# Adding the experts' rows into DRAM with accumulating indirect transfers, in a four-layer block with a routed feed-forward layer

**Trace summary.** The page is one execution under the profiler, slowest core; times in us unless marked ns, Lnnn a source line. Parts: engine busy times, 40 slices in busy tenths (PEclk is TensorE's granted clock), DMA queues, the critical chain, the costliest instruction groups (busy, mean ns, idle before and its releaser), DMA issues. The chain is left out here.

```text
span 2151.6 us, 38307 instructions
## 1 busy us (share of the span) xinstructions
PE 1036.0 (48%) x13626; PEld 825.0 (38%) x13626; DVE 1103.8 (51%) x2942; ACT 639.5 (30%) x1363; POOL 791.4 (37%) x1008
## 2 busy tenths in 40 slices
PE   5588802510056773234332000799994045224998
PEld 4466602410045552233231000699983022112676
DVE  5477758789522222877885000011110576786786
ACT  4356501420001110122120000455552012102998
POOL 4365558068000001433522776000002657552333
PEclk8667755965555555655665555899997577567999
DMA  8423397771365444220001222677773111000011
GB/s 240 143 102 112 118 177 133 149 151 29 77 128 140 130 106 126 65 78 20 7 13 39 72 73 66 185 217 222 221 218 100 31 29 39 21 19 10 16 30 35
DMA packets 332869, 209.32 MB, mean 97 GB/s; under 512 B 143025, under 2 KB 299954, under 8 KB 332594
## 3 DMA queue, kind: packets, MB, share of 16 engines
q1 hardware_dynamic: 302978, 179.65, 31.4%
q0 software_dynamic: 8192, 16.79, 2.7%
q10 hardware_dynamic: 21552, 10.98, 2.2%
HBM read 133.04 MB, written 74.32 MB: 96 GB/s over the span
## 5 line engine op out<-in xcount | busy, mean ns | idle before, releaser
L1286 DVE TENSOR_TENSOR ex_ys<-ex_yp,ex_pack 128x256 f32<-128x256 f32 x71 | 30.2, 425 | 433.1 <-PE ex_yp L1336 433.1
L1403 POOL DMA_INDIRECT gl_yk<-scratch_ys,gl_sl x128 | 129.2, 1010 | 40.7 <-issue 37.1
L1145 POOL DMA_INDIRECT scratch_xs<-rt_rows,rt_sl x128 | 123.1, 962 | 50.1 <-issue 36.0
L1336 PEld LDWEIGHTS ex_yp<-ex_pack,ex_hT 128*128 128x128 f32 x1136 | 137.8, 192 | 3.6
L1336 PE MATMUL ex_yp<-ex_pack,ex_hT 128*128 128x128 f32 x1136 | 138.1, 275 | 0.0
L1326 PE MATMUL ex_hp<-ex_xT,ex_pack 128*128 128x256 f32 x568 | 136.7, 384 | 0.0
L1295 ACT ACTIVATE ex_xT<-ex_xp,ex_cols 128x256 f32<-128x256 f32 x71 | 40.1, 565 | 300.6 <-PE ex_xp L1319 300.6
L1303 ACT ACTIVATE ex_hT<-ex_hp,ex_pack 128x256 f32<-128x256 f32 x284 | 119.3, 471 | 25.0 <-PE ex_hp L1326 23.4
L1319 PE MATMUL ex_xp<-ident,ex_xin 128*128 128x128 f32 x142 | 29.0, 287 | 202.8 <-DMA ex_xin<-scratch_xs 202.7
L1524 PE MATMUL gl_main<-ident,gl_h 128*128 128x128 f32 x64 | 17.6, 434 | 221.6 <-DVE gl_h L102 221.6
L669 PE MATMUL fi_F<-fi_toep,fi_vst 128*128 128x192 f32 x256 | 51.5, 349 | 122.1 <-DVEq L608 90.7
(11 more groups left out here) (276 smaller groups left out, 3238.6 us busy)
## 6 DMA issues: line engine op xcount, KB each, us to landing
ex_pack<-in_pack SPq DMA_DIRECT2D x71, 578.0 KB, 3.8
fi_toep<-in_fir_pad SPq DMA_DIRECT2D x32, 384.0 KB, 3.6
scratch_xs<-di_zrow SPq DMA_DIRECT2D x1, 9088.0 KB, 33.8
ex_xin<-scratch_xs SPq DMA_DIRECT2D x71, 128.0 KB, 2.4
scratch_ys<-ex_ys SPq DMA_DIRECT2D x71, 128.0 KB, 2.2
fi_vwin<-scratch_v SPq DMA_DIRECT2D x16, 512.0 KB, 10.8
scratch_v<-di_vt SPq DMA_DIRECT2D x16, 256.0 KB, 2.4
scratch_k<-di_kt SPq DMA_DIRECT2D x16, 256.0 KB, 2.5
```

The costliest lines, as they stand in the source:

```text
L1145: pool.indirect_dma_start(out=scr["xs"], out_offset=bass.IndirectOffsetOnAxis(ap=sl[u][:, k, t:t + 1], axis=0), in_=rows[u][:, t, :], in_o ...
L1336: ins = pe.matmul(y_ps[i % 2][:, s * D:(s + 1) * D], hT[i % 2][:, f, s * P:(s + 1) * P], down_of(i, f), start=(f == 0), stop=(f == FC - 1))
L1403: pool.indirect_dma_start(out=yk[m][u][:, n, t, :], out_offset=None, in_=scr["ys"], in_offset=bass.IndirectOffsetOnAxis(ap=sl[m][u][:, n, ...
```

**Old kernel.**

| | before |
|---|---|
| median of the runs | 2156.78 us (2154.2 to 2156.84) |
| profiled execution / span | 2153.47 / 2151.6 us |
| busy PE, DVE, ACT, POOL | 1036.0, 1103.8, 639.5, 791.4 us |
| 1240 to 1375 us (scatters, start of the experts) | POOL busy 76.70 us |
| 1380 to 1640 us (experts) | PE busy 248.78 of 260 us, granted clock 1.00, DMA share 0.71, POOL 0.00 |
| 1700 to 1740 us (gate loop) | DVE busy 26.71 of 40 us, POOL 31.56, PE 22.68, granted clock 0.69 |
| expert weights, rows in, results out (to landing) | 3.8, 2.4, 2.2 us |

**Computes.**

```python
def _L0_ffn_ref(x, g1, be1, mix_w, mix_b, g2, be2, router_w, w1, b1, w2, b2):
    n = layer_norm(x, g1, be1)
    x = x + n + (n @ mix_w + mix_b)
    res = x                                           # "x2" in the kernel
    flat = layer_norm(x, g2, be2).reshape(-1, D)      # 8192 tokens x 128
    probs = softmax(flat @ router_w)
    topw, topi = top_k(probs, 2)
    combine = sum(one_hot(topi, 8) * topw[..., None], axis=1)
    h = silu(einsum('td,edf->tef', flat, w1) + b1)    # 512 wide
    y = einsum('tef,efd->ted', h, w2) + b2
    out = einsum('te,ted->td', combine, y)
    return res + out.reshape(B, S, D)

x = x + layernorm(L0_attn(layernorm(x)))
x = x + layernorm(_L0_ffn_ref(layernorm(x), ...))
x = x + layernorm(L1_attn(layernorm(x)))              # q, k, v, a, g; y = scan(sigmoid(a), k*v)
x = x + layernorm(L1_ffn(layernorm(x)))
```

**Modification.** A row of `xs` is now 130 elements wide: 128 of the token, then the token's number and its gate. It is laid in SBUF twice per sequence, once for each of the two experts, before the scatter; VectorE writes the two last columns. Unused slots of `xs` hold zeros and the number of one of 256 spare rows. At the start of the routing stage SyncE stores `x2` to a new DRAM tensor `f`. In the expert stage VectorE adds the bias and, in a second instruction, multiplies by the gates; GpSimd copies the token numbers to integers and adds the tile's two blocks of 128 rows into `f` with two indirect transfers that add. Before a tile's two transfers it waits until those of all tiles before it have landed. The gate loop loads `f` by plain transfers on SyncE, two groups deep, and the gathers and the gated sums are gone. The rings in the expert stage go from 4 to 6 input tiles and from 2 to 3 output tiles.

```diff
--- before.py
+++ after.py
...
         zrow = sb("zrow", [P, D])
+        prow, spare = sb("prow", [P, TR // P, XW]), sb("spare", [P, TR // P], I32)
         st, mv, rstd = two("st", [P, TPS, 6]), two("mv", [P, TPS, 2]), two("rstd", [P, TPS])
...
         STORES = 6 * 2
-        CONSTS = 7 + 2 * CPT + 1 + H
+        CONSTS = 10 + 2 * CPT + 1 + H
         SS = 128
...
-            sp.wait_ge(consts, 1)
-            sp.dma_start(scr["xs"].rearrange("(p a) d -> p a d", p=P), zrow[:, :].unsqueeze(1).to_broadcast([P, NTL * TR // P, D])).then_inc(zst, 16)
+            sp.wait_ge(consts, 10)
+            for n in range(TR // P):
+                sp.dma_start(scr["xs"].rearrange("(a s p) d -> s p a d", p=P, s=TR // P)[n], prow[:, n:n + 1, :].to_broadcast([P, NTL, XW])).then_inc(zst, 16)
+                sp.dma_start(scr["f"][(NT + n) * P:(NT + n + 1) * P, :], zrow[:, :]).then_inc(zst, 16)
...
             sp.wait_ge(stored, 16 * STORES * (PAIRS + 1))
-            sp.wait_ge(zst, 16 * (BATCH + 1))
+            sp.wait_ge(zst, 16 * (BATCH + 2 * TR // P))
...
                 const(pool.memset(dst[:, :], value))
+            const(pool.memset(prow[:, :, :], 0.0))
+            const(pool.iota(spare[:, :], pattern=[[P, TR // P]], base=NT * P, channel_multiplier=1))
+            const(pool.tensor_copy(prow[:, :, D], spare[:, :]))
             const(pool.affine_select(out=ident[:, :], in_=ident[:, :], compare_op=ALU.not_equal, fill=1.0,
...
 PACK = 2 * FF + D + FC
+XW = D + 2
 I32 = mybir.dt.int32
...
         slots = sb("slots", [P, TOPK, NT])
-        rows = [sb(f"rows{u}", [P, TPS, D]) for u in range(2)]
+        rows = [[sb(f"rows{u}{k}", [P, TPS, XW]) for k in range(TOPK)] for u in range(2)]
+        toki, tok = sb("toki", [P, NT], I32), sb("tok", [P, NT])
         sl = [sb(f"sl{u}", [P, TOPK, TPS], I32) for u in range(2)]
...
         rows_in, sent, staged = [sem("rows_in0"), sem("rows_in1")], [sem("sent0"), sem("sent1")], sem("staged")
-        freed, pool_waits, weights_in = sem("freed"), sem("pool_waits"), sem("weights_in")
+        freed, pool_waits, weights_in, marked, f_out = sem("freed"), sem("pool_waits"), sem("weights_in"), sem("marked"), sem("f_out")
         block = ctx.enter_context(nc.Block())
...
                 sp.sem_inc(freed, 1)
+            sp.dma_start(scr["f"][0:NT * P, :].rearrange("(t p) d -> p t d", p=P), res["x2"][:, :, :]).then_inc(f_out, 16)
             with sp.Fori(0, BATCH // 2) as i:
...
                     sp.wait_ge(freed, 2 * i + u + 1)
-                    sp.dma_start(flat(rows[u][:, :, :]), scr["c1"][bass.ds(2 * i + u, 1), :, :].rearrange("a p n -> (a p) n")).then_inc(rows_in[u], 16)
+                    for k in range(TOPK):
+                        sp.dma_start(rows[u][k][:, :, 0:D], scr["c1"][bass.ds(2 * i + u, 1), :, :].rearrange("a p (t d) -> (a p) t d", t=TPS)).then_inc(rows_in[u], 16)
+            sp.wait_ge(f_out, 16)
...
             const(pool.iota(ioti[:, :], pattern=[[1, NTL]], base=0, channel_multiplier=0))
+            const(pool.iota(toki[:, :], pattern=[[P, NT]], base=0, channel_multiplier=1))
             pool.wait_ge(slots_ready, 1)
...
                 pool.wait_ge(staged, b + 1)
-                wait_apart(pool, rows_in[u], 16 * (m + 1), pool_waits)
+                wait_apart(pool, rows_in[u], 16 * TOPK * (m + 1), pool_waits)
+                wait_apart(pool, marked, TOPK * (b + 1), pool_waits)
                 for k in range(TOPK):
...
                         pool.indirect_dma_start(out=scr["xs"], out_offset=bass.IndirectOffsetOnAxis(ap=sl[u][:, k, t:t + 1], axis=0),
-                                                in_=rows[u][:, t, :], in_offset=None).then_inc(sent[u], 16)
+                                                in_=rows[u][k][:, t, :], in_offset=None).then_inc(sent[u], 16)
...
         def _(dve):
-            dve.wait_ge(consts, 4)
+            dve.wait_ge(consts, 5)
             link = Chain(dve, own)
...
             link(dve.tensor_copy(iot[:, :], ioti[:, :]))
+            link(dve.tensor_copy(tok[:, :], toki[:, :]))
             link(dve.reduce_max(m1[:, :], R[:, :, :], axis=AX.X))
...
+            for b in range(BATCH):
+                t = slice(b * TPS, (b + 1) * TPS)
+                if b >= 2:
+                    dve.wait_ge(freed, b + 1)
+                for k in range(TOPK):
+                    dve.tensor_copy(rows[b % 2][k][:, :, D], tok[:, t])
+                    dve.tensor_copy(rows[b % 2][k][:, :, D + 1], res["gate"][:, k, t]).then_inc(marked, 1)
+
...
         SUB = TR // P
-        RX, RW = 4, 4
+        RX, RW, RY = 6, 4, 3
         cols = res["ex_cols"]
-        xin = [sb(f"xin{u}", [P, SUB, D]) for u in range(RX)]
+        xin = [sb(f"xin{u}", [P, SUB, XW]) for u in range(RX)]
+        to = [sb(f"to{u}", [P, SUB], I32) for u in range(RY)]
         pack = [sb(f"pack{u}", [P, PACK]) for u in range(RW)]
...
         hT = [sb(f"hT{u}", [P, FC, TR]) for u in range(2)]
-        ys = [sb(f"ys{u}", [P, SUB, D]) for u in range(2)]
+        yb = [sb(f"yb{u}", [P, SUB, D]) for u in range(2)]
+        ys = [sb(f"ys{u}", [P, SUB, D]) for u in range(RY)]
         x_ps = [pb(f"xp{u}", [P, 512]) for u in range(2)]
...
         rows_in, pack_in = [sem(f"rows_in{u}") for u in range(RX)], [sem(f"pack_in{u}") for u in range(RW)]
-        out_done = [sem("out_done0"), sem("out_done1")]
+        out_done, staged, biased = sem("out_done"), sem("staged"), sem("biased")
         block = ctx.enter_context(nc.Block())
         ident, tile_e = res["ident"], res["tile_e"]
-        xs, yr = (scr[n].rearrange("(i s p) d -> i p s d", p=P, s=SUB) for n in ("xs", "ys"))
+        xs = scr["xs"].rearrange("(i s p) d -> i p s d", p=P, s=SUB)
         up_of = lambda i, f: pack[i % RW][:, f * P:(f + 1) * P]
...
-            for j in range(RX):
+            for j in range(RW):
                 rows(j)
                 weights(j)
+            for j in range(RW, RX):
+                rows(j)
             for i in range(NTL):
-                sp.wait_ge(ys_ready, i + 1)
-                sp.dma_start(yr[i], ys[i % 2][:, :, :]).then_inc(out_done[i % 2], 16)
+                if i + RW < NTL:
+                    sp.wait_ge(biased, i + 1)
+                    weights(i + RW)
                 if i + RX < NTL:
-                    sp.wait_ge(xt_done, i + 1)
+                    sp.wait_ge(ys_ready, i + 1)
+                    sp.wait_ge(staged, i + 1)
                     rows(i + RX)
-                    sp.wait_ge(y_done, i + 1)
-                    weights(i + RW)
-            for u in range(2):
-                sp.wait_ge(out_done[u], 16 * ((NTL - u + 1) // 2))
+
+        @block.gpsimd
+        def _(pool):
+            for i in range(NTL):
+                pool.wait_ge(rows_in[i % RX], 16 * (i // RX + 1))
+                if i >= RY:
+                    pool.wait_ge(out_done, 16 * SUB * (i - RY + 1))
+                pool.tensor_copy(to[i % RY][:, :], xin[i % RX][:, :, D]).then_inc(staged, 1)
+                pool.wait_ge(staged, i + 1)
+                pool.wait_ge(ys_ready, i + 1)
+                if i:
+                    pool.wait_ge(out_done, 16 * SUB * i)
+                for s in range(SUB):
+                    pool.indirect_dma_start(out=scr["f"], out_offset=bass.IndirectOffsetOnAxis(ap=to[i % RY][:, s:s + 1], axis=0),
+                                            in_=ys[i % RY][:, s, :], in_offset=None, compute_op=ALU.add).then_inc(out_done, 16)
+            pool.wait_ge(out_done, 16 * SUB * NTL)
...
                 dve.wait_ge(y_done, i + 1)
-                if i >= 2:
-                    dve.wait_ge(out_done[i % 2], 16 * (i // 2))
-                dve.tensor_tensor(ys[i % 2][:, :, :], y_ps[i % 2][:, 0:SUB * D].rearrange("p (s d) -> p s d", s=SUB),
-                                  b2_of(i).unsqueeze(1).to_broadcast([P, SUB, D]), ALU.add).then_inc(ys_ready, 1)
+                dve.tensor_tensor(yb[i % 2][:, :, :], y_ps[i % 2][:, 0:SUB * D].rearrange("p (s d) -> p s d", s=SUB),
+                                  b2_of(i).unsqueeze(1).to_broadcast([P, SUB, D]), ALU.add).then_inc(biased, 1)
+                if i >= RY:
+                    dve.wait_ge(out_done, 16 * SUB * (i - RY + 1))
+                dve.wait_ge(biased, i + 1)
+                dve.tensor_tensor(ys[i % RY][:, :, :], yb[i % 2][:, :, :], xin[i % RX][:, :, D + 1:D + 2].to_broadcast([P, SUB, D]), ALU.mult).then_inc(ys_ready, 1)
...
                 for s in range(SUB):
-                    ins = pe.transpose(x_ps[j % 2][:, s * P:(s + 1) * P], xin[j % RX][:, s, :], ident[:, :])
+                    ins = pe.transpose(x_ps[j % 2][:, s * P:(s + 1) * P], xin[j % RX][:, s, 0:D], ident[:, :])
                 ins.then_inc(xt_done, 1)
...
                 if i >= 2:
-                    pe.wait_ge(ys_ready, i - 1)
+                    pe.wait_ge(biased, i - 1)
                 for s in range(SUB):
...
         st, mv, rstd = each("st", [P, TPS, 6]), each("mv", [P, TPS, 2]), each("rstd", [P, TPS])
```

(73 more changed lines are left out.)

**Effect.** New time over old: 1.0409, so slower.

The changed kernel takes 2245.84 us (2238.72 to 2247.27, four runs) against 2156.78 us (2154.2 to 2156.84, four runs as well). The ratio is 1.0409, with a 95% interval of 1.0386 to 1.0433: 4.1% slower.

What follows compares the result with a forecast made beforehand. The prediction took TensorE to bound the expert stage before the change and the chain of adding transfers after it. From 2157 us, minus 84 (gate loop), plus 82 (expert stage), 7 (clock) and 8 (routing): 2170 us, range 2100 to 2245 us.

Steps and rivals of the forecast that it cites:

- The chain: Expert stage: each tile's additions wait for the previous tile's; 0.82 + 1.28 + 2.2 us, 4.3 us a turn if adding is free.
- the price of adding: Expert stage: estimated 0.9 us more a turn because the destination is read too, so 5.2 us a tile, 82 us lost.
- The comparison: Expert stage before the change: about 287 us for 71 tiles, 4.04 us each, against which the new turn was priced.
- The allowance of 7 us for a falling clock: Expert stage: TensorE idles a fifth of the time, so its clock may fall below 1.00; 7 us lost.
- The gate loop: Gate loop as a whole: 45 us at its start, 26 us of gated sums, 13 us of norm waits; 84 us gained.
- The start: Gate loop, first group: with plain loads VectorE's statistics can start near 1650 us instead of 1694.7 us; 45 us gained.
- The lost gated sums of the later groups: Gate loop, three later groups: 32 gated sums fewer each, at 4.29 us for 16; 26 us gained.
- The waits for GpSimd's powers: Gate loop: GpSimd, freed of gathers, answers the norms sooner; one wait read at 5.73 us, 13 us counted over the loop.
- Routing: Routing: twice as many row loads, extra columns and the wait for VectorE's last routing results; about 8 us lost.

**Why the prediction had the right direction and the wrong size.**

**The main cause.** In the expert stage each tile's two adding transfers wait until those of the tile before have landed, and that chain takes 5.98 us a tile (median), where the stage used to take 3.86 us. This made the stage 171 us longer (286.7 to 457.7 us), more than the 106 us that the gate loop gave back. With all additions kept, but even and odd tiles added into different tensors so that a tile waits only for the one two before, the turn was 3.90 us, the stage 301.5 us, and the kernel took 2081 us against 2149 us for the kernel before on that chip. With the waits kept and the additions made plain writes, the turn was 4.30 us and the kernel took 2119 us. Either the overlap or the cheaper transfer turns the result round in time; but both kernels ran once, and neither forms the full sum (the first leaves out the odd tiles' part, the second keeps only the last row written). Late results were not the cause: in every turn of the changed kernel the rows to be added were ready 5.3 us or more before their transfer.

**The chain was named rightly.** The prediction built the turn from the wait to the first transfer, the step to the second and the second's landing, and got 4.3 us without the cost of adding. The kernel with plain writes measured 4.30 us: 1.27 us to the second transfer where 1.28 was forecast, and 3.03 us from there to the next tile's first, forecast as 2.2 us to the landing and 0.82 us behind it.

**The step that failed is the price of adding.** It was an estimate of 0.9 us a turn, with no row behind it. It measured 1.68 us, by the medians with and without the addition. Most of that was not where the estimate looked for it, in the DMA engines' reading of the destination. The instruction on GpSimd grew from 0.96 to 1.56 us, twice a turn, and only 0.48 us came behind it. Over 71 tiles the miss is (5.98 - 5.2) x 71 = 55 us.

**Three smaller terms of the same stage added to it.** Of 70 turns, 16 were over 6.3 us, so the mean was 6.21 us: 16 us. With six tiles of weights in flight in place of four the mean fell to 5.99 us and the stage by 16 us, so the landings depend in part on the weights' traffic, in a way that stays open. The comparison took 4.04 us a tile before the change, the whole stage divided by 71. That has the start of the stage in it; tiles followed each other every 3.86 us: 13 us. The rest, some 5 us, lies at the ends of the stage. The allowance of 7 us for a falling clock was not needed as such: TensorE's granted clock was 0.92 between 1400 and 1790 us, and the chain left it the time.

**The gate loop gave back more than forecast: 106 us, not 84.** The start was right: the first group's statistics began 3 us after VectorE was ready, not 49. The lost gated sums of the later groups are 26 us by the rows, as forecast. The waits for GpSimd's powers were undersized at 13 us: they summed to 28.3 us and vanished with the gathers that had stood in GpSimd's queue. One long wait had been read and the rest guessed; the trace of the kernel before had the sum.

**The first stage was left out of the sum.** The fill of the row buffer, its rows now 130 columns wide, and of `f`'s spare rows held SyncE's queue until 71.9 us, the first results were stored 17 us later, and routing began 20 us later. Fill transfers that were cut and scattered in the same way but kept 128 columns made no difference to the kernel before (ratio 0.9997). Two small fills more than in the change did not make the first stage's fills end later either (69.0 us against 68.6 to 70.0 us), so the width of the rows is the likely cause; it was not tried alone.

**Routing was right as a whole:** 7.2 us against 8; its parts were not told apart.

Together: 2170 + 82 for the expert stage - 22 for the gate loop + 20 for the first stage - 1 gives 2249 us; measured were 2245.84 us. These are differences between two profiled executions, and the one of the kernel before was 3.3 us shorter than its median.

**Why the wait was there.** The Trainium skill, "DMA: Bandwidth & Descriptors", section "Rules for kernel authors", says that an accumulating transfer reads its destination and writes it later, that nothing holds the bytes in between, and that another write landing then is lost, so that one has to wait for the earlier transfer's semaphore. No run here adds into the same rows without the wait, so none shows a loss. By that rule a single target needs the wait where two experts' tiles hold the same token. Two tiles of one expert never do, since a token's two experts differ (only unused slots share the spare rows, which nobody reads); a kernel that waits only where the expert changes was not tried. The Trainium skill, "DMA: Bandwidth & Descriptors", section "Anatomy of one DMA — SWDGE (gpsimd) path" puts about 2 us of fixed time on a transfer, mostly the receipt of its last write. The 2.2 to 2.4 us to landing of the plain scatters agree with that. The same section of the Trainium skill calls descriptor generation small, which the step from 0.96 to 1.56 us for an addition does not bear out: the measurement decides.

**What to carry to other kernels.**

Accumulating into one DRAM tensor by a transfer per tile puts the whole time of a transfer, from issue to landing, into each turn of the loop. Compare that turn with the steady distance between tiles, not with the stage divided by their number. A second target whose sum is taken later let the issue of one tile run under the landing of the other, and brought the stage to 301.5 us; storing the second target's start values cost some 3 us in routing, and how dear the extra sum in the gate loop is was not measured. Ask first which transfers can meet in the same rows at all: here only those of different experts can. Before pricing an operation that no row shows, ask what it costs the engine that issues it as well as what it costs in the DMA engines, and give the range room for both.

**What the runs showed of the hardware that I had not expected.**

- An indirect transfer of 128 rows of 512 bytes occupies GpSimd for 0.96 us when it writes and for 1.56 us when it adds, at the same addresses and beside the same traffic.
- Adding is slow to land but overlaps well: with two tiles in flight a transfer took 4.9 us to land, and yet a tile of two transfers was issued every 3.90 us, which is GpSimd's own time, with TensorE at a granted clock of 1.00.
- An adding transfer of 128 rows of 512 bytes went in 144 packets, the same transfer as a plain write in 32.
- Filling 9.45 MB in rows of 130 columns, with two small fills between, ran at 186 GB/s (199 to 206 GB/s on another chip) where 9.3 MB in rows of 128 columns ran at 270 GB/s, all from 20 to 50 us; scattering the rows made no difference (271 GB/s).
